# Window attention in an eight-core macaron block: scores and second product in four blocks per tile, a new order on all engines, weights in pieces

## The diff under test

- `scores` and `outputs` are each cut into four blocks of 32 matmuls, called as (par, half) and (par, half) again; in the step other TensorE work stands between most of the blocks. `pe_s` now counts twice per tile, once for each `par`, and the mask addition of one `par` waits for its own count alone.
- The step of each engine has a new order: the second product of a tile begins in the step of its scores, `turn_prob` of both halves stands in one step, the second half of the values comes earlier, and `scale_out`, `f_gated` and `resid2` move to the head of VectorE's step. ScalarE and GpSimd are reordered to suit; their calls are the same.
- `Wqkv` is laid out in HBM as six column pieces of 512, with the value columns already sorted by parity (on the host); it is loaded, split, stored and reloaded piece by piece. The layer's other weights are loaded in five pieces.

The diff, cut to its core (the reordered steps of ScalarE and GpSimd, the second half of the second stack's step and the changes of shape that follow are left out):

```diff
 
 LW = PAIRS * DIM + 2 * HID + NF * DIM
+LW_COLS = [(0, 512), (512, 1024), (1024, 1024 + HID), (1024 + HID, 1024 + 2 * HID), (1024 + 2 * HID, LW)]
+LW_STEP = 16 * len(LW_COLS)
 NVEC = 3 + 2 * NF
 LEAD = 4
 V_DMAS = 2 * (WPT + 1)
@@ -105,8 +108,8 @@
         x1 = sb("x1", [P, 2 + SEQ])
 
         w_stage = sb("w_stage", [P, 3 * INNER])
-        w_pair = sb("w_pair", [P, 2, 2, 3 * INNER], F16)
-        w_split = nc.dram_tensor("w_split", (DEPTH, P, 2, 3 * INNER), F16, kind="Internal").ap()
+        w_pair = sb("w_pair", [P, 2, NSPLIT, 2, CH], F16)
...
-        def load_stage(sp, l):
-            sp.dma_start(w_stage[:, :], Wqkv[l, :, :]).then_inc(w_loaded, 16)
-
-        def load_pair(sp, G):
-            sp.dma_start(w_pair[:, G % 2, :, :], w_split[G % DEPTH, :, :, :]).then_inc(pair_loaded[G % 2], 16)
+        def load_stage(sp, G, c):
+
+            a, b = SPLIT_COLS[c]
+            if G >= 1:
+                sp.wait_ge(w_low_done, NSPLIT * (G - 1) + c + 1)
+            sp.dma_start(w_stage[:, a:b], Wqkv[G, c, :, :]).then_inc(w_loaded[c], 16)
+
+        def store_split(sp, G, c):
+
+            sp.wait_ge(w_low_done, NSPLIT * G + c + 1)
+            sp.dma_start(w_split[G, c, :, :, :], w_pair[:, G % 2, c, :, :]).then_inc(split_stored[c], 16)
+
+        def load_pair(sp, G, pieces):
+            for c in pieces:
+                sp.dma_start(w_pair[:, G % 2, c, :, :], w_split[G % DEPTH, c, :, :, :]).then_inc(pair_loaded[G % 2], 16)
 
         def load_lw(sp, G):
-            sp.dma_start(lw[:, G % 2, :], lw_in[G % DEPTH, :, :]).then_inc(lw_loaded, 16)
+            for a, b in LW_COLS:
+                sp.dma_start(lw[:, G % 2, a:b], lw_in[G % DEPTH, :, a:b]).then_inc(lw_loaded, 16)
 
...
-                def next_qkv(G, T_first):
-
+                def next_pieces(T):
+
+                    l, G, s = place(T)
+                    more = l + 1 < DEPTH
                     if k == 0:
-                        sp.wait_ge(w_low_done, NSPLIT * G)
-                        load_stage(sp, G)
-                    elif G >= DEPTH + 2:
-                        sp.wait_ge(pe_v, tile_done(T_first - 1, 1, 2))
-                        load_pair(sp, G)
+                        if l == 0 and s < 3:
+                            for c in (2 * s, 2 * s + 1):
+                                store_split(sp, 0, c)
+                        if l > 0 and s == 0:
+                            for c in (4, 5):
+                                store_split(sp, G, c)
+                        if more and s >= 2:
+                            for c in (2 * s - 4, 2 * s - 3):
+                                store_split(sp, G + 1, c)
+                        if more:
+                            for c in ((0, 1, 2), (3, 4), (5,), ())[s]:
+                                load_stage(sp, G + 1, c)
+                    elif more and G + 1 >= DEPTH + 2:
+                        if s == 0:
+                            sp.wait_ge(pe_v, tile_done(T - 1, 1, 2))
+                        load_pair(sp, G + 1, (2 * s, 2 * s + 1))
 
                 def next_lw(G, T_first):
 
                     if G >= k * DEPTH + 2:
                         sp.wait_ge(dve_x2, tile_done(T_first - 1))
-                        sp.wait_ge(lw_loaded, 16 * G)
+                        sp.wait_ge(lw_loaded, LW_STEP * G)
                         load_lw(sp, G)
 
                 sp.wait_ge(v_zeroed, k + 1)
                 if k == 0:
-                    sp.wait_ge(w_low_done, NSPLIT)
-                    sp.dma_start(w_split[0, :, :, :], w_pair[:, 0, :, :]).then_inc(split_stored, 16)
                     load_lw(sp, 1)
                 for T in range(T0, T_END):
                     l, G, s = place(T)
-                    more = l + 1 < DEPTH
-                    if s == 0 and more:
-                        next_qkv(G + 1, T)
...
                     last.then_inc(pe_tqk, 1)
 
-                def scores(T):
+                def scores(T, par, half):
                     p = T % 2
-                    pe.wait_ge(dve_o, tile_done(T - 1, 1, 2))
-                    pe.wait_ge(act_k, tile_done(T, 3, 4))
-                    pe.wait_ge(pool_carry, tile_done(T))
-                    for pair in range(PAIRS):
-                        for par in range(2):
-                            for w in range(WPT):
-                                r = slice(par * DH, (par + 1) * DH)
-                                last = pe.matmul(sv[par][w * WIN:(w + 1) * WIN, pair * KEYS:(pair + 1) * KEYS],
-                                                 qT[r, p, pair, w * WIN:(w + 1) * WIN],
-                                                 kT[r, p, pair, w * WIN:w * WIN + KEYS],
-                                                 start=True, stop=True, skip_group_check=True)
-                    last.then_inc(pe_s, 1)
+                    if half == 0:
+                        pe.wait_ge(dve_o, tile_done(T - 1, par, 2))
+                        if par == 0:
+                            pe.wait_ge(act_k, tile_done(T, 3, 4))
+                            pe.wait_ge(pool_carry, tile_done(T))
+                    for pair in range(4 * half, 4 * half + 4):
+                        for w in range(WPT):
+                            r = slice(par * DH, (par + 1) * DH)
+                            last = pe.matmul(sv[par][w * WIN:(w + 1) * WIN, pair * KEYS:(pair + 1) * KEYS],
+                                             qT[r, p, pair, w * WIN:(w + 1) * WIN],
+                                             kT[r, p, pair, w * WIN:w * WIN + KEYS],
+                                             start=True, stop=True, skip_group_check=True)
+                    if half == 1:
+                        last.then_inc(pe_s, 1)
 
...
-                def outputs(T, par):
+                def outputs(T, par, half):
 
                     v = T % 2
-                    if par == 0:
-                        pe.wait_ge(dve_masked, tile_done(T, 1, 2))
-                        pe.wait_ge(v_loaded[v], windows_done(T))
-                    pe.wait_ge(act_p, tile_done(T, par, 2))
-                    for j in range(PAIRS // 2):
+                    if half == 0:
+                        if par == 0:
+                            pe.wait_ge(dve_masked, tile_done(T, 1, 2))
+                            pe.wait_ge(v_loaded[v], windows_done(T))
+                        pe.wait_ge(act_p, tile_done(T, par, 2))
+                    for j in range(2 * half, 2 * half + 2):
                         for w in range(WPT):
                             for half_of in range(2):
                                 r = slice(half_of * KEYS, (half_of + 1) * KEYS)
@@ -514,7 +534,7 @@
                                 last = pe.matmul(sv[half_of][w * WIN:(w + 1) * WIN, c:c + DH],
                                                  pT[r, 4 * par + j, w * WIN:(w + 1) * WIN], vw[r, v, w, c:c + DH],
                                                  start=True, stop=True, skip_group_check=True)
-                    if par == 1:
+                    if par == 1 and half == 1:
                         last.then_inc(pe_pv, 1)
 
                 def turn_out(T, half_of):
@@ -526,7 +546,7 @@
 
...
                     if n == TILES[0]:
-                        if in_stack(t - 2):
-                            turn_prob(t - 2, 1)
-                            outputs(t - 2, 0)
+                        if in_stack(t):
+                            project(t, 2)
                         if in_stack(t - 1):
                             turn_qk(t - 1, 0)
-                            turn_qk(t - 1, 1)
                         if in_stack(t - 3):
                             f_rep(t - 3)
+                        if in_stack(t - 1):
+                            turn_qk(t - 1, 1)
+                        if in_stack(t - 2):
+                            outputs(t - 2, 1, 0)
                         if in_stack(t):
                             project(t, 3)
                         if in_stack(t - 2):
-                            outputs(t - 2, 1)
+                            outputs(t - 2, 1, 1)
                         if in_stack(t - 3):
                             f_hidden(t - 3)
                         if in_stack(t - 1):
                             turn_qk(t - 1, 2)
+                        if in_stack(t):
+                            values(t, 0)
+                        if in_stack(t - 1):
                             turn_qk(t - 1, 3)
-                        if in_stack(t):
-                            values(t, 0)
                         if in_stack(t - 3):
                             f_w2(t - 3)
-                        if in_stack(t - 1):
-                            scores(t - 1)
                         if in_stack(t - 2):
                             turn_out(t - 2, 0)
+                        if in_stack(t - 1):
+                            scores(t - 1, 0, 0)
+                            scores(t - 1, 0, 1)
+                        if in_stack(t):
```

(178 more changed lines are left out.)

199 lines of the change are left out of this document (87 added, 112 removed).

## What the kernel has to compute

```python
def attn_layer(x, Wqkv, qs, ksc, Wo):            # 16 heads of 64, windows of 32
    q, k, v = split(x @ Wqkv)                    # 128 -> 3 x 1024
    q = l2norm(q) * qs; k = l2norm(k) * ksc
    q, k = rotary(q), rotary(k)                  # with xpos scale
    # each query window of 32 sees its own and the window before: 64 keys
    sim = einsum('bhwie,bhwje->bhwij', q, look(k)) * 8.0
    attn = softmax(where(mask, -max, sim))
    return einsum('bhwij,bhwje->bhwie', attn, look(v)) @ Wo

def ffn_layer(x, g, b, W1, b1, W2, b2):
    a, gate = split((layernorm(x) * g + b) @ W1 + b1)
    return a * gelu(gate) @ W2 + b2

def stack(x):                                    # DEPTH = 6
    for i in range(6):
        x = attn_layer(shift_tokens(x), ...) + x
        x = ffn_layer(shift_tokens(x), ...) + x
    return x

x = x + 0.5 * stack(layernorm(x))
x = x + global_attention(layernorm(x))           # sigmoid attention, 16 heads of 8
x = x + 0.5 * stack(layernorm(x))                # the same weights again
```

## Baseline

| | us |
|---|---|
| median of 3 runs | 950.57 (945.86 to 974.92) |
| profiled execution, its own time | 949.4 |
| span of its slowest core | 947.6 |
| spans of the 8 cores | 929.5 to 947.6 |
| mean granted TensorE clock of the slowest core | 0.938 |
| busy over the span: TensorE matmul | 776.8 (82%) |
| TensorE weight load | 576.2 (61%) |
| VectorE | 680.3 (72%) |
| ScalarE | 639.6 (67%) |
| GpSimd | 668.6 (71%) |

### Its profile

One profiled execution on the slowest core, in us unless ns is written; L12 is line 12 of the kernel. 1 busy time (PEld: TensorE's weight loads), 2 busy tenths in 40 slices (PEclk: granted clock), 3 DMA queues, 4 the chain that ended last, 5 costly groups with the idle time before them and its releaser, 6 DMA issues. The chain is left out here.

```text
span 947.6 us, 36555 instructions; the slowest of 8 cores (929.5 to 947.6 us)
## 1 busy us (share of the span) xinstructions
PE 776.8 (82%) x14774; PEld 576.2 (61%) x14774; DVE 680.3 (72%) x1216; ACT 639.6 (67%) x1317; POOL 668.6 (71%) x1022
## 2 busy tenths in 40 slices
PE   3779789889798798899865975888897998898885
PEld 1257667667676676677753222566676776676764
DVE  2669788888798778998535324787787877878762
ACT  3458688778687777788643833577766786787573
POOL 3788889889798868898504006787887887888750
PEclk9989999999999999999986986899999999999997
DMA  8622732732813623322104100231343324332220
GB/s 262 196 52 69 197 93 68 203 93 64 207 48 92 185 67 110 116 75 64 47 2 158 66 1 25 67 113 48 111 139 91 114 55 123 120 92 72 57 58 9
DMA packets 36151, 90.67 MB, mean 96 GB/s; under 512 B 7824, under 2 KB 10384, under 8 KB 32144
## 3 DMA queue, kind: packets, MB, share of 16 engines
q1 hardware_dynamic: 35984, 88.33, 33.0%
HBM read 34.63 MB, written 9.63 MB: 47 GB/s over the span
## 5 line engine op out<-in xcount | busy, mean ns | idle before, releaser
L997 POOL TENSOR_TENSOR rot<-t 128x512 f32<-128x512 f32 x168 | 213.0, 1274 | 26.1 <-DVE t L849 24.6
L1036 POOL TENSOR_TENSOR qkn<-rot,rn 128x512 f32<-128x512 f32 x168 | 176.7, 1065 | 1.9
L662 ACT ACTIVATE sq<-duo 128x512 f32<-128x512 f32 x168 | 100.7, 599 | 84.1 <-PE duo L444 83.2
L848 DVE TENSOR_TENSOR t<-duo,table 128x512 f32<-128x512 f32 x168 | 115.0, 685 | 39.0 <-ACT sq L662 22.2
L442 PE MATMUL duo<-w_pair,in_hi 128*128 128x512 f16 x252 | 101.6, 403 | 25.7 <-POOL in_lo L1026 13.6
L1043 POOL TENSOR_TENSOR prob<-prob,smax 128x512 f32<-128x512 f32 x84 | 86.3, 1045 | 40.6 <-DVE smax L869 40.6
L849 DVE TENSOR_TENSOR t<-duo,table 128x512 f32<-128x512 f32 x168 | 114.1, 679 | 0.0
L533 PE MATMUL ps<-oT,lw 128*128 128x128 f32 x672 | 93.3, 294 | 14.7 <-issue 12.0
L855 DVE TENSOR_REDUCE n<-sq 128x16 f32<-128x1024 f32 x84 | 101.7, 1210 | 2.9 <-ACT sq L662 1.9
L476 PE MATMUL duo<-ident,qkn 128*128 128x128 f32 x672 | 94.8, 280 | 9.5 <-POOL qkn L1036 9.1
L443 PE MATMUL duo<-w_pair,in_hi 128*128 128x512 f16 x252 | 101.8, 404 | 0.0
(11 more groups left out here) (128 smaller groups left out, 1626.0 us busy)
## 6 DMA issues: line engine op xcount, KB each, us to landing
arena<-arena SPq DMA_DIRECT2D x252, 128.0 KB
lw<-in_layer_w SPq DMA_DIRECT2D x12, 1045.0 KB, 5.9
arena<-arena SPq DMA_DIRECT2D x168, 64.0 KB
w_stage<-in_wqkv SPq DMA_DIRECT2D x6, 1536.0 KB, 15.1
w_split<-w_pair SPq DMA_DIRECT2D x6, 1536.0 KB, 8.3
w_pair<-w_split SPq DMA_DIRECT2D x6, 1536.0 KB, 7.0
qks<-in_qks SPq DMA_DIRECT2D x1, 768.0 KB, 6.6
rope<-in_rope SPq DMA_DIRECT2D x1, 512.0 KB, 6.1
```

What stands on the lines that cost most here:

```text
L848: dve.tensor_tensor(t1[:, b, :].rearrange("p (h d) -> p h d", d=DH), src, cos, ALU.mult)
L997: pool.tensor_tensor(rot[:, c, :], t1[:, c % 2, :], t2[:, c % 2, :], ALU.add).then_inc(pool_add, 1)
L1036: pool.tensor_tensor(qkn[:, c, :].rearrange("p (h d) -> p h d", d=DH), rot[:, c, :].rearrange("p (h d) -> p h d", d=DH), rn[:, c, :].unsqu ...
```

## A guess before measuring

TensorE, nearest to full, was taken to stall on instruction supply: 29.5 + 8.8 + 12.0 = 50.3 us, of which 60%, 30 us, closes, so 950.6 - 30 = 920 us. Range 888 to 956 us, 8 times in 10.

## Timing with the edit

The kernel now needs 5.1% less time.

| | before | after |
|---|---|---|
| median, us | 955.57 (945.86 to 974.92, 4 runs) | 904.72 (903.64 to 906.42, 4 runs) |
| ratio to before | | 0.949, 95% interval 0.944 to 0.954 |
| profiled execution, span of its slowest core | 947.6 | 901.9 |
| mean granted TensorE clock of that core | 0.938 | 0.957 |

The account below looks back on a forecast made before the run.

Parts of the forecast that it names:

- The bound and the stall: TensorE, busy 88% between 100 and 200 us, is nearest to full; instructions arrive too slowly in runs of 128 tiny matmuls.
- The 60%: Share of TensorE's 50.3 us of issue time counted as closing: 30 us, from 950.6 to 920 us.
- the 50.3 us: TensorE's issue time before score matmuls, second product and output product: 29.5 + 8.8 + 12.0 us; all gone, near 900 us.
- GpSimd as next bound: GpSimd, busy 87% between 100 and 200 us, would bound some of the gain from closing the issue time.
- the two blocks of scores that stand together: Score blocks (0,0) and (0,1), of 32 matmuls each, still stand together; a reason to count only 60%.
- The pieces: Weights loaded in pieces, where one transfer took 15.1 us to landing; priced at nothing.
- The arithmetic and its busy times stay: The change leaves the arithmetic and its busy times as they were; no change counted.
- The other side: New order makes VectorE, GpSimd and ScalarE wait, some 1.5 us in each of 42 tiles, about 975 us; over 2% slower: 0.12.

## Review

### Why the prediction was right, and where its steps missed

The main cause: TensorE was the fullest engine and stood still for 50.3 us in front of three groups of matmuls because its next block of 256 instructions had not arrived; the change leaves about 6 us of that. It took the kernel from 955.57 to 904.72 us (ratio 0.949, 0.944 to 0.954). Between 100 and 200 us TensorE is now busy 99 of 100 us, and the first stack went from 469.0 to 432.2 us.

- **The bound and the stall, read right.** The prediction took TensorE as the bound and the idle time without a releaser as instructions arriving too slowly in a run of 128 tiny matmuls. The stalls sit in the middle of a run, 34, 37, 39 and 42 matmuls before its end in four layers, and from one to the next TensorE has 2816 instructions, 11 times 256, each time. All 236 stalls over 0.4 us on the 8 cores end at the same place in a block of 256 instructions, 2.2 to 3.3 us after the start of the last instruction packet. Cutting the runs removed them in the old order as well (34.3 to 3.0 us in 300). No run changed the supply of instructions by itself.
- **The 60% was too low.** The prediction counted on 60% of the 50.3 us, 30 us, and left the rest for GpSimd as next bound and for the two blocks of scores that stand together. Some 88% closed, and the time fell by 51 us. GpSimd reached 94% between 100 and 200 us without holding TensorE, and 64 scores in a row (1.10 us) did not stall.
- **The pieces were priced at nothing.** Wrong. With the weights in whole transfers again the changed kernel took 920.70 us instead of 904.72, and stalls before the output product came back, 5.0 us on one core and 11.8 on another. The 12.0 us of issue time at that product was not a matter of dense runs alone: in a stall of 4.47 us of the trace before the DMA engines are some 90% busy with data, and the instruction packet starts 1.8 us into the stall. In the old order pieces cut it from 9.7 to 1.8 us (100 to 400 us, one core). Cut runs did as much there with whole transfers (none left on core 2, 3.1 us over the span on core 0), so the two parts overlap.
- **"The arithmetic and its busy times stay" was wrong.** Blocks of one half of the heads use one half of TensorE's rows. 64 such matmuls take 1.10 us, 64 that alternate between the halves 0.86, and the scores' busy time rose from 70.9 to 97.1 us. The Trainium skill, "TensorE: Matmul & The Clock Gate", section "The mechanism", says that a weight load overlaps matmuls in flight only where its row group differs; the two durations go that way. The cut itself is part of the rise: one half after the other in a single run of 128 it is 82.6 us. The kernel paid this and gained: with alternating blocks the busy time was 74.8 us and the kernel took 982.14. There the chain of mask, maximum and exponent starts only after the last block, and the first block waits for both halves of the output before it.
- **The other side was nearer than its 0.12 made it look.** The prediction named waits among the in-order engines as the way to a slower kernel, 1.5 us in each of 42 tiles, some 975 us. (Its terms do not give that: 42 x 1.5 = 63 us on top of the expected 920 would be 983.) With the blocks in the old order just that happened, at 1021.78 us: the stalls gone, 31.8 us of new waits in 300. The new order is what makes the blocks pay. By itself it is worth 0.7% (ratio 0.993): it gains 12 us in the first stack, where the runs stall less, and loses 10 in the second, where the output product waits behind 128 scores and the granted clock falls. With the runs cut, the output product moves between the two halves and the loss is gone (361.0 us for the second stack, 371.7 with the runs joined).

So the three parts are not rivals. Order and pieces without the cut give 0.979; the cut on top gives 0.949; the cut without the order costs 7%. Which moves of the new order do this was not tried one by one. With the runs joined in the new order the score stalls are 13 of 1.1 us on average, before 16 of 1.8 us. The packet takes as long in both (median 2.6 us from its start to the stall's end), so TensorE has more work left when the packet starts. Whether that comes from the slower runs (one half after the other, 1.89 us for 128 instead of 1.48) or from the places where a block of instructions now ends stays open.

### What to carry to other kernels

Idle time of the fullest engine named "issue" in the middle of a run of tiny instructions is time to win: cut the run and put long instructions between the blocks. The sign is that the instructions between two such stalls, with weight loads and waits, are a multiple of 256, as here. Cut along the line on which the results are consumed (here the half whose mask and maximum come first), even if the matmuls themselves get slower, and reorder the other engines with it, or new waits eat the gain. Where such a stall is longer beside a large transfer, split the transfer too.

### What the runs showed of the hardware

- TensorE's instructions came in 118 packets of 16.4 KB, one for 256 instructions. Every stall over 0.4 us named issue in the kernel before (236 on 8 cores) ended at the same place in a block of 256, 2.2 to 3.3 us after the last packet started.
- Matmuls of 64x32 weights and 64 columns on one half of the rows: 64 in 1.10 us (17 ns each). Alternating between halves: 64 in 0.86 us (13 ns each).
- Half a microsecond more of waiting was followed, in part of the tiles, by a slower TensorE: after a wait of 1.58 us two groups of six matmuls took 1.65 and 1.48 us, after one of 1.08 us 0.93 and 0.83. That is the lower of the two levels (1.2 GHz) against the full clock (2.4 GHz); between 760 and 820 us the granted clock was 0.91 in the one kernel and 1.00 in the other.
- Beside whole transfers of 1.5 and 1 MB the instruction packet started up to 2.3 us into a stall, and TensorE stood for up to 4.9 us without instructions. In the changed kernel, between 100 and 400 us on core 2, the longest stall was 2.4 us with whole transfers and 0.5 us with the same bytes in pieces of 256 KB or less.
